# The first step sizes of a state-space unit made in the ending of the block before it, in a buffer shared with the query products

## The diff under test

The step sizes of unit 0 (tokens of chunks 0 and 1) are made in `first_layer`: TensorE multiplies them after the transposes of chunk 6's quantized tokens and before the last transposes of `xn_T`, into PSUM banks 4 and 5; ScalarE takes the exponential before the last quantization step; VectorE clips between the scales and the rounding of the last chunk. In `state_space` these three operations and the waits for them are gone for unit 0, and the semaphore counts are one lower for the later units. The buffer `dt` (two halves of 1024) is now allocated outside both stages, and the query products use it too in place of a buffer of their own. Three semaphores are added to the first stage.

```diff
-    SEMS = (92, 11, 24, 19, 53, 24, 3, 24)
+    SEMS = (95, 11, 24, 19, 53, 24, 3, 24)
...
-        dt = sb(own, "m_dt", [P, 2, U])
+        dt = m["dt"]
...
                 def step(n):
-                    if n >= 1:
-                        pe.wait_ge(s_dte, ONE + n)
+                    if n >= 2:
+                        pe.wait_ge(s_dte, ONE + n - 1)
...
-                step(0)
...
                 def step_exp(n):
-                    act.wait_ge(s_dtp, ONE + n + 1)
+                    act.wait_ge(s_dtp, ONE + n)
...
-                step_exp(0)
                 act.wait_ge(s_pad, ONE + 1)
                 first_of_batch(0)
                 for r, (n, m) in enumerate(items):
-                    if m == 0:
-                        act.wait_ge(s_dt, ONE + n + 1)
+                    if m == 0 and n >= 1:
+                        act.wait_ge(s_dt, ONE + n)
...
                 def clip(n):
-                    dve.wait_ge(s_dte, ONE + n + 1)
+                    dve.wait_ge(s_dte, ONE + n)
...
                 rise(0)
-                clip(0)
...
-        Bm, prod_N = sb(own, "l_B", [P, B, C]), sb(own, "l_prod", [P, B, C])
+        Bm, prod_N = sb(own, "l_B", [P, B, C]), m["dt"]
...
                 back(NCH - 1)
                 quant_T(NCH - 2, 1)
+                pe.wait_ge(s_par, ONE + 48)
+                for k in range(2):
+                    mm = nc.tensor.matmul(ps[:, 4 + k], m["wdt"][:], xn_T[:, 512 * k:512 * k + 512], start=True, stop=True)
+                mm.then_inc(p_dt, 1)
                 normal_T(NCH - 1, 0)
                 quant_T(NCH - 1, 2)
...
                 quant_scales(NCH - 1)
+                dve.wait_ge(a_dt, ONE + 1)
+                nc.vector.tensor_scalar(m["dt"][:, 0], m["dt"][:, 0], 0.001, 0.02, ALU.max, ALU.min).then_inc(d_dt, 1)
                 quant_round(NCH - 1)
...
                 quant_T(NCH - 2, 1)
+                act.wait_ge(p_dt, ONE + 1)
+                nc.scalar.activation(m["dt"][:, 0], ps[:, 4:6].rearrange("p b t -> p (b t)"), ACT.Exp, bias=m["cols"][:, 0:1]).then_inc(a_dt, 1)
                 quant_steps(NCH - 1)
...
-            ("wdt", [P, P]), ("diag", [P, NS_ + 1, P]))}
+            ("wdt", [P, P]), ("diag", [P, NS_ + 1, P]), ("dt", [P, 2, 4 * T]))}
```

More of the change, by code:

```diff
@@ L306, in first_layer @@
         s_const, s_acc = sem("const"), sem("acc")
-        s_par, s_A, s_mch = (sem("m_" + n) for n in ("par", "A", "chain"))
+        s_par, s_A, s_mch, p_dt, a_dt, d_dt = (sem("m_" + n) for n in ("par", "A", "chain", "pdt", "adt", "ddt"))
         s_bn, s_ag, s_ln, s_rs, s_nm = (sem("g_" + n) for n in ("bn", "ag", "ln", "rs", "nm"))
```

## The computation

```python
# first block: 12 linear attention layers, a feed-forward with weights of +-1, then
x = x + s * g
xn = _layernorm(x, axis=-1)
# second block, token mixer, u = xn
log_dt = jnp.einsum('blh,gh->blg', u, W_dt) + b_dt
dt = jnp.clip(jnp.exp(log_dt), DT_MIN, DT_MAX)      # the step sizes
A = -jnp.exp(A_log)
Z = jnp.einsum('blh,hn->blhn', dt, A)
A_bar = jnp.exp(Z)                                  # the decays, 16 states
...
x = x * a_t + bu_t
y = jnp.einsum('bhn,hn->bh', x, C_p) + D_p * u_t
```

## Baseline

| | before |
|---|---|
| time, median of 3 runs | 2034.63 us |
| the profiled execution: its own time, its span | 2036.2 us, 2034.4 us |
| busy over the span: TensorE, VectorE, ScalarE, GpSimd | 1863.4, 1399.6, 1215.3, 791.1 us |
| VectorE busy in 510 to 632 us (122 us, inside the state-space stage) | 121.8 us |
| longest waits of VectorE in 476 to 636 us that a first occurrence explains: for the exponential of the step sizes, for TensorE's sums | 3.7 us, 1.2 us |
| mean granted TensorE clock over the span | 0.966 of full speed |

### Profiler output for the unedited kernel

How to read it: one execution, slowest core, us unless ns; L and a number is a source line. 1 busy time by engine, 2 the same in 40 slices (tenths; PEclk the granted TensorE clock), 3 DMA queues, 4 the chain that set the end, 5 groups by cost and what they waited for, 6 DMA issues and landing times. The chain is left out here.

```text
span 2034.4 us, 42494 instructions
## 1 busy us (share of the span) xinstructions
PE 1863.4 (92%) x17384; PEld 1333.7 (66%) x17397; DVE 1399.6 (69%) x2043; ACT 1215.3 (60%) x2386; POOL 791.1 (39%) x506
## 2 busy tenths in 40 slices
PE   7999999996998768799999999996799999969998
PEld 5888774444887557566767666664566666646665
DVE  3333346766998973587878787873799999955554
ACT  4434445675543675466767676664699999952222
POOL 2111115652000660034444444444788888830000
PEclk9999999997999998899999999997799999989999
DMA  3100000000000002000000000000000000015442
GB/s 84 31 26 23 23 15 1 1 1 0 1 1 10 1 1 65 14 2 2 1 2 2 1 2 2 2 2 1 1 2 2 2 2 2 1 42 127 95 95 58
DMA packets 34465, 37.90 MB, mean 19 GB/s; under 512 B 7680, under 2 KB 22688, under 8 KB 34272
## 3 DMA queue, kind: packets, MB, share of 16 engines
q1 hardware_dynamic: 34272, 35.17, 6.8%
HBM read 32.61 MB, written 2.56 MB: 17 GB/s over the span
## 5 line engine op out<-in xcount | busy, mean ns | idle before, releaser
L2265 POOL TENSOR_TENSOR b_lg<-b_lg,b_decay 128x2048 f32<-128x2048 f32 x64 | 291.0, 4547 | 51.1 <-DVE b_lg L2229 51.0
L1947 POOL TENSOR_TENSOR gl_AT<-gl_AT 128x768 f32<-128x768 f32 x64 | 130.2, 2034 | 298.6 <-DVE gl_AT L1892 298.6
L2192 ACT ACTIVATE b_lg<-b_lg,b_nm 128x256 f32<-128x256 f32 x512 | 217.5, 501 | 6.9 <-DVE b_nm L2234 6.9
L2229 DVE TENSOR_SCALAR b_lg<-ps 128x2048 f32<-128x2048 f32 x64 | 146.7, 2291 | 38.1 <-PE ps L2094 36.9
L2111 PE MATMUL ps<-eye,b_lg 128*128 128x128 f32 x1024 | 140.5, 281 | 14.5 <-ACT b_lg L2192 13.8
L2234 DVE TENSOR_REDUCE b_nm<-b_lg 128x8 f32<-128x2048 f32 x64 | 145.7, 2276 | 1.7 <-POOL b_lg L2265 1.5
L2111 PEld LDWEIGHTS ps<-eye,b_lg 128*128 128x128 f32 x1024 | 113.4, 143 | 47.8 <-ACT b_lg L2192 23.6
L232 DVE TENSOR_TENSOR_SCAN m_g<-m_du,m_a 128x1028 f32<-128x1028 f32 x64 | 140.9, 2275 | 2.8 <-ACT m_a L204 1.3
L171 PE MATMUL ps<-m_diag,m_g 128*128 128x128 f32 x1024 | 128.7, 286 | 14.3 <-DVE m_g L232 11.2
L171 PEld LDWEIGHTS ps<-m_diag,m_g 128*128 128x128 f32 x1024 | 123.0, 199 | 22.6 <-DVE m_g L232 21.2
L2430 ACT ACTIVATE x_a<-ps,x_b 128x512 f32<-128x512 f32 x72 | 49.5, 687 | 134.7 <-PE ps L2382 121.7
(11 more groups left out here) (387 smaller groups left out, 4612.5 us busy)
## 6 DMA issues: line engine op xcount, KB each, us to landing
x_gb<-gate_rows SPq DMA_DIRECT2D x14, 1024.0 KB, 9.6
l_w<-in_wl SPq DMA_DIRECT2D x12, 386.5 KB, 3.1
x_res<-in_x SPq DMA_DIRECT2D x8, 256.0 KB, 4.1
x_gb<-gate_rows SPq DMA_DIRECT2D x16, 128.0 KB, 2.9
out<-x_res SPq DMA_DIRECT2D x8, 256.0 KB, 2.3
x_w<-in_x_w SPq DMA_DIRECT2D x3, 576.0 KB, 4.6
l_spread<-kw_rows SPq DMA_DIRECT2D x12, 64.0 KB
l_spread<-kw_rows SPq DMA_DIRECT2D x12, 48.0 KB
```

The costliest lines, as they stand in the source:

```text
L1947: nc.gpsimd.tensor_tensor(A[:, 0], A[:, 0], A[:, 1], ALU.add).then_inc(s_sum, 1)
L2192: ins = nc.scalar.activation(lg[:, s % LG, k // 2, k % 2], lg[:, s % LG, k // 2, k % 2], ACT.Exp, bias=nm[:, s % LG, k:k + 1])
L2229: nc.vector.tensor_scalar(lg[:, s % LG].rearrange("p g t k -> p (g t k)"), ps[:, 0:4].rearrange("p g k -> p (g k)"), -CLAMP, CLAMP, ALU.ma ...
L2265: nc.gpsimd.tensor_tensor(lg[:, s % LG].rearrange("p g t k -> p g (t k)"), lg[:, s % LG].rearrange("p g t k -> p g (t k)"), decay[:].rearr ...
```

## Measured

Run time stayed within half a per cent, down by 0.19%.

Over 20 runs of each kernel the changed one takes 2032.16 us (median; 2026.98 to 2037.91) and the one before 2036.39 us (2033.47 to 2043.65). The ratio is 0.9981, with a 95% interval of 0.9972 to 0.9990: some 3.9 us faster, between 2.0 and 5.7 us. (The two medians lie 4.2 us apart; the text goes by the ratio and its interval.) The kernel before is 1.8 us slower over these 20 runs than over the first three of them, which were known (2034.63 us).

A forecast was written before the change was run, and what follows sets the result against it. The prediction took VectorE's scans to bound the state-space unit, so an earlier first scan ends it earlier: 2034.6 - 5.4 (chain removed) + 0.1 (cost in the first block's ending) = 2029.3 us, range 2027.2 to 2031.8.

The forecast's parts named there:

- What bounds the stage: State-space unit: VectorE busy 121.8 of 122 us between 510 and 632 us, so it ends earlier as its first scan does.
- The chain removed: Start of the state-space unit: without products, exponential and clip, the first scan starts near 488.6 instead of 494.02, 5.4 us earlier.
- The cost in the ending: End of the first block: the three operations fit into waits, cost near 0 (0.1 us in the sum), 0.6 us to spare.
- The clock: First state-space items: TensorE at half clock, about the same delay; if half for six more states, 2034.7 us, not faster.
- the old 1.20 us of waiting: First state-space items, at 506 us: TensorE's half clock costs VectorE 1.2 us, expected to stay about the same.
- The sum: Whole kernel: 2034.6 us before, less 5.4 at the unit's start, plus 0.1, gives 2029.3 us.
- Faster by over 0.2%: Whole kernel: chance 0.76 of being faster by over 0.2%, against 0.21 within it and 0.03 slower.

## Looking back

### Why the mechanism held and the forecast gain was too large

The changed kernel is faster because a serial chain of three operations, the products of the step sizes, their exponential and their clip, no longer stands between the start of the state-space stage and its first scan: that scan starts 5.40 us earlier in the stage. The forecast was a gain of 5.3 us and a time of 2029.3 us; measured are some 3.9 us and 2032.16 us, above the forecast range. Two terms of the sum were mis-sized: what the three operations cost in the ending of the first block (put at 0.1 us, measured 0.37) and the waits while TensorE is at half clock (put at no change, measured 0.46 us more in the profile). The level of the kernel before, from which the sum starts, was 1.8 us too low.

- **What bounds the stage.** The prediction said that VectorE's scans bound the state-space stage, so that the stage ends earlier by as much as its first scan starts earlier. This held. From the first scan to the last 22 both kernels take the same but for the waits named below (99.00 and 99.46 us).
- **The chain removed: 5.4 us.** It said that products, exponential and clip would leave the stage's start, and the first scan come 5.4 us earlier. Measured from VectorE's first instruction of the stage, the scan starts after 1.54 us instead of 6.94: 5.40 us. This is the main cause of the measured gain of 0.19%. With the chain made a second time at the stage's start the distance was 6.94 us again, and no gain in time was left that is clear of noise (ratio 0.9991, 0.9979 to 1.0002); with the buffers alone changed the time did not move (ratio 0.9999, 0.9990 to 1.0008).
- **The cost in the ending: "near 0", 0.1 us in the sum.** Here the first term was mis-sized: from the last residual addition to the first instruction of the next stage it is 0.37 us. The prediction laid the clip into VectorE's free time and did not ask what GpSimd does then. GpSimd makes the units of the last chunk in 1.06 us alone and in 1.43 us beside the clip, and the block's last chain goes through it. Even where the prediction laid it, at about 481.1 to 481.8 us, the clip would have met GpSimd's instruction (480.66 to 481.72 in the kernel before). With the clip held back until GpSimd had finished, GpSimd took 1.06 us and the ending 11.74 us, as before the change (11.73). The Trainium skill, "GPSIMD Engine Reference", section "Specifications", states that GpSimd's SBUF interfaces are shared with VectorE and contended by instructions in a two-port mode or with two SBUF inputs. The trace agrees in that GpSimd lost 0.37 us beside the clip; in which mode the clip ran no run here shows. The rest of the term held: the products took 1.88 us in the changed kernel's profile, not 3.75, since the clock was at full in this execution, and the exponential was ready long before ScalarE's next step. In another kernel's profile, with the clip held back, they took 3.31 us and the ending still 11.73 us.
- **The clock: "about the same delay".** It named TensorE's half clock as the open item and expected the old 1.20 us of waiting. Measured are 1.57 us in the changed kernel's profile, and 0.46 us more from the first scan to the last 22. In the eight kernels that were profiled the clock rose between 0.9 us before and 6.2 us after TensorE's first sum, and VectorE's waits went from none to 1.57 us with it; in the two that had products whose results nobody reads in front of the sums there were none. So this term has no fixed size, and nothing here lays the 0.46 us to the change: the three kernels with the chain at the stage's start had delays of 3.5 to 5.2 us, the three without it and without unread products 3.0 to 6.2 us. Whether the delay of one kernel changes as much from run to run is not shown, as each was profiled once. The Trainium skill, "TensorE: Matmul & The Clock Gate", section "What's actually happening", says that the instant of the change varies by ±500 ns, with where the first matmul falls in a free-running window. That it varies the eight profiles bear out, but in the six without unread products the delays lie 3.2 us apart, and the measurement decides.
- **The sum.** From the last residual addition to the last 22 scans the gain is 5.40 - 0.37 - 0.46 = 4.57 us where 5.3 was forecast. In the profiled executions another 0.8 us is lost later. The largest loss is in the quantized feed-forward, where eight products ran almost wholly at half clock (4.66 us against 2.53) and one sequence took 7.57 us instead of 6.48; nothing of the change is there, and with only the buffer changed the same products took 4.22 us. Over 20 runs the gain is 3.9 us, between 2.0 and 5.7. With the clip held back and two unread products in front of the sums, the gain to the last 22 scans was 6.74 us in the one profile and the ratio 0.9955 (0.9940 to 0.9970).
- **The time itself, 2029.3 us, range 2027.2 to 2031.8.** Measured are 2032.16 us, 2.9 us above the forecast and 0.4 above the range. Most of the distance is not in the change: the three runs of the kernel before had their median at 2034.63 us, 20 runs at 2036.39, that is 1.8 us higher. The range was laid around a level known from three runs, while single runs of the changed kernel lie 11 us apart with a granted clock from 0.961 to 0.970.
- **The chances.** "Faster by over 0.2%" was given 0.76. With a forecast gain of 0.26% and terms of 0.4 us each on the losing side, the bound of 4.1 us was closer than that. The measured 0.19% lies just inside it, and the interval, 0.10 to 0.28%, holds the bound, so the runs do not decide between the two.

### What to carry to other kernels

A serial chain at the start of a stage, over which the bounding engine idles, can be made in the waits of the stage before: here 5.4 us of it came off. Before an instruction is put in an engine's free time, look at what the other engines do at that moment, GpSimd beside VectorE above all; here one wait on GpSimd's semaphore made the placement free: the ending of the block took 11.74 us, against 11.73 before the change. And a gain of a few microseconds in a kernel whose runs differ by ten is placed by stretches of the trace between two fixed instructions, not by the total. A stretch is still one execution: with unread products alone it was 6.36 us shorter than before the change, while the runs gave 1.6 to 5.5 us.

### What the runs showed of the hardware

- A VectorE clip of 128x1024 f32 (0.69 us) overlapping GpSimd's 128x512 f32 multiplication made the latter take 1.43 us instead of 1.06, in all three profiles in which the clip started 0.16 to 0.17 us before it; in the five without that overlap it took 1.06. Holding the clip back by a semaphore and nothing else brought the 1.06 us back.
- At half clock TensorE's sums of one state take longer than VectorE's scan: in the changed kernel the sums of the first two states took 6.78 us, 6.2 us of it at half clock, that is 3.4 us a state against 2.2 us a scan. With 3.0 to 6.2 us at 1.2 GHz after the first sum VectorE waited 0.15 to 1.57 us. In the two kernels with two unread products of 512 columns ahead of the sums, 3.43 and 3.75 us long, there were no such waits.
- In the kernel before, the products of the step sizes at the stage's start did lift the clock (full from about 491.4 us, granted 1.00 in 492 to 494), but TensorE had nothing to do until 496.37 and was at 0.50 again when the sums began.
